# Reordered loads in a two-layer graph attention kernel: rows read into the residual buffer, adjacency blocks issued at other steps

## What was changed

- The rows of graphs 0 and 1 go straight into `xres`, in blocks of four tiles, and their layer norm reads them there; these two graphs no longer use `x_in` and have no second read. Graph 0 has semaphores of its own, `lead_loaded`.
- The first adjacency block of graph 0 is issued after the first four row tiles' `rstd`, the other three after `beta` of the first phase has been broadcast. The blocks of graph 1 are issued at steps 14 and 20 of phase 0 and 1 and 7 of phase 1. In the loop the four blocks of the next graph are issued at step 20 of the layer-1 phase and at steps 0, 5 and 11 of the layer-0 phase, instead of at steps 8, 16, 24 and 31 of the layer-1 phase.
- In the opening GpSimd forms `rstd` for four tiles at once, VectorE instead of ScalarE copies the transposed tiles out of PSUM and sums their columns, seven tiles behind the statistics, and the weights' columns are formed three tiles later.

```diff
@@ -38,8 +38,8 @@
     def __init__(self, p, odd, layer, graph, parity):
         self.p, self.odd, self.layer, self.graph, self.parity = p, odd, layer, graph, parity
         self.prev = self.next = None
-        self.adj_after = None
-        self.first = isinstance(p, int) and p == 0
+        self.adj_at = {}
+        self.x_kept = False
 
 
 def gat_kernel(nc, x, adj, w_l0, a_l0, w_l1, a_l1, out):
@@ -56,6 +56,7 @@
     FV = F + 1
     XS = 4
     GS = 2
+    LAG = 7
 
 
     TILE_AT = {1 + (6 * t) // 5: t for t in range(T)}
@@ -63,7 +64,6 @@
     FACTOR_AT = REDUCE_AT + 1
     EXP_AT = FACTOR_AT + 2
     SPREAD_AT = EXP_AT + 1
-    FREED_AT = {min(NQ * c + NQ, STEPS - 1): c for c in range(NC)}
     HIGH_AT = STEPS - NQ + 4
     REST_AT = HIGH_AT + 2
 
...
@@ -143,6 +143,7 @@
         vconst_made = sem("vconst_made")
         x_loaded = [sem(f"x_loaded{i}") for i in range(XS)]
         adj_loaded = [sem(f"adj_loaded{c}") for c in range(NC)]
+        lead_loaded = [sem(f"lead_loaded{c}") for c in range(NC)]
         res_loaded = [sem(f"res_loaded{c}") for c in range(NC)]
         out_stored = [sem(f"out_stored{c}") for c in range(NC)]
         stats_made = sem("stats_made")
...
@@ -199,6 +201,9 @@
 
             a, b, c = make(0, 0, 0, 0), make(1, 1, 0, 1), make(2, 0, 1, 0)
             a.next, b.prev, b.next, c.prev = b, a, c, b
+            a.x_kept = b.x_kept = True
+            a.adj_at = {14: (1, 1, 0), 20: (1, 1, 1)}
+            b.adj_at = {1: (1, 1, 2), 7: (1, 1, 3)}
             return [a, b]
 
         def middle(r):
@@ -206,7 +211,8 @@
             a, b = make(2 * r, 0, 1, r - 1), make(2 * r + 1, 1, 0, r + 1)
             a.prev, a.next, b.prev = make(2 * r - 1, 1, 0, r), b, a
             b.next = make(2 * r + 2, 0, 1, r)
-            a.adj_after = r + 1
+            a.adj_at = {20: (b.graph, b.parity, 0)}
+            b.adj_at = {0: (b.graph, b.parity, 1), 5: (b.graph, b.parity, 2), 11: (b.graph, b.parity, 3)}
             return [a, b]
 
         def closing():
@@ -242,12 +248,15 @@
                 wait(sp, h_made, j - XS + 1)
                 sp.dma_start(x_in[:, t % XS, :], x_rows[graph, :, t, :]).then_inc(x_loaded[t % XS], 16)
 
+            def residual_after(graph, parity, c):
+                sp.wait_ge(out_stored[c], 16 * (graph - 1))
+                sp.wait_ge(out_made, 16 * (graph - 2) + 4 * c + 4)
+                residual(graph, parity, c)
+
             def residual(graph, parity, c):
-                if not (isinstance(graph, int) and graph < 2):
-                    sp.wait_ge(out_stored[c], 16 * (graph - 1))
-                    sp.wait_ge(out_made, 16 * (graph - 2) + 4 * c + 4)
+                lead = isinstance(graph, int) and graph == 0
                 sp.dma_start(xres[:, parity, TC * c:TC * c + TC, :],
-                             x_rows[graph, :, TC * c:TC * c + TC, :]).then_inc(res_loaded[c], 16)
+                             x_rows[graph, :, TC * c:TC * c + TC, :]).then_inc(lead_loaded[c] if lead else res_loaded[c], 16)
 
             def store(graph, parity, c):
                 sp.wait_ge(out_made, 16 * graph + 4 * c + 4)
@@ -272,15 +281,16 @@
 
             def phase(ph):
                 nxt = ph.next
-                if ph.layer == 0:
+                own = ph.layer == 0 and not ph.x_kept
+                if own:
                     for c in range(NC - 1):
-                        residual(ph.graph, ph.parity, c)
+                        residual_after(ph.graph, ph.parity, c)
                 if ph.prev is not None and ph.prev.layer == 1:
                     store(ph.prev.graph, ph.prev.parity, NC - 1)
-                if ph.layer == 0:
-                    residual(ph.graph, ph.parity, NC - 1)
-                if nxt is not None and nxt.layer == 0:
-                    for t in range(XS if ph.first else 0, T):
+                if own:
+                    residual_after(ph.graph, ph.parity, NC - 1)
+                if nxt is not None and nxt.layer == 0 and not nxt.x_kept:
+                    for t in range(T):
                         x_tile(nxt.p, nxt.graph, t)
                 if ph.layer == 1:
                     store(ph.graph, ph.parity, 0)
@@ -295,13 +305,14 @@
                 if ph.layer == 1 and nxt is not None:
                     store(ph.graph, ph.parity, 2)
 
-            for t in range(T):
-                x_tile(0, 0, t)
-                if t == XS - 1:
-                    weights(0, w_l0, a_l0)
-                    weights(1, w_l1, a_l1)
-            for t in range(XS):
-                x_tile(1, 1, t)
+            residual(0, 0, 0)
+            residual(0, 0, 1)
+            weights(0, w_l0, a_l0)
+            residual(0, 0, 2)
+            residual(0, 0, 3)
+            weights(1, w_l1, a_l1)
+            for c in range(NC):
+                residual(1, 1, c)
             beta(0)
             beta_rest(0)
             program(sp, phase)
@@ -315,7 +326,6 @@
             def adj_load(graph, parity, c):
                 pool.dma_start(adj_t[:, parity, c, :, :], adj[graph, c, :, :, :]).then_inc(adj_loaded[c], 16)
 
-            adj_load(0, 0, 0)
             nc.gpsimd.memset(ones[:], 1.0)
             nc.gpsimd.memset(minus_half[:], -0.5)
             nc.gpsimd.memset(eps[:], EPS)
@@ -326,36 +336,38 @@
                                     pattern=[[-1, P]], channel_multiplier=1).then_inc(consts_made, 1)
             pool.wait_ge(consts_made, 2)
 
-            def tile_rstd(n, t):
+            def tile_rstd(n, t, lot=1):
                 j, q = 16 * n + t, t % 8
-                pool.wait_ge(moments_made, j + 1)
-                wait(pool, h_made, j - 7)
-                col = slice(q, q + 1)
-                nc.gpsimd.tensor_tensor(vareps[:, col], moment[:, q, 1:2], eps[:], ALU.add).then_inc(rstd_steps, 1)
+                pool.wait_ge(moments_made, j + lot)
+                wait(pool, h_made, j + lot - 8)
+                cols = slice(q, q + lot)
+                nc.gpsimd.tensor_tensor(vareps[:, cols], moment[:, cols, 1], eps[:, 0:lot],
+                                        ALU.add).then_inc(rstd_steps, 1)
                 pool.wait_ge(rstd_steps, 4 * j + 1)
-                nc.gpsimd.tensor_tensor(rstd[:, col], vareps[:, col], minus_half[:], ALU.pow).then_inc(rstd_steps, 1)
+                nc.gpsimd.tensor_tensor(rstd[:, cols], vareps[:, cols], minus_half[:, 0:lot],
+                                        ALU.pow).then_inc(rstd_steps, 1)
                 pool.wait_ge(rstd_steps, 4 * j + 2)
-                nc.gpsimd.tensor_tensor(scaled[:, col], moment[:, q, 0:1], rstd[:, col],
+                nc.gpsimd.tensor_tensor(scaled[:, cols], moment[:, cols, 0], rstd[:, cols],
                                         ALU.mult).then_inc(rstd_steps, 1)
                 pool.wait_ge(rstd_steps, 4 * j + 3)
-                nc.gpsimd.tensor_tensor(shift[:, col], zero[:], scaled[:, col], ALU.subtract).then_inc(rstd_steps, 1)
+                nc.gpsimd.tensor_tensor(shift[:, cols], zero[:, 0:lot], scaled[:, cols],
+                                        ALU.subtract).then_inc(rstd_steps, 4 * lot - 3)
 
             def phase(ph):
                 for s in range(STEPS):
                     if ph.next is not None and s in TILE_AT:
                         tile_rstd(ph.next.p, TILE_AT[s])
-                    if ph.adj_after is not None and s in FREED_AT:
-                        c = FREED_AT[s]
-                        pool.wait_ge(g_made, COLS * ph.p + T * c + T)
-                        adj_load(ph.adj_after, ph.parity, c)
-
-            for t in range(T):
-                tile_rstd(0, t)
-                if t % 4 == 3 and t // 4 + 1 < NC:
-                    adj_load(0, 0, t // 4 + 1)
-            for c in range(NC):
-                pool.wait_ge(adj_loaded[c], 16)
-                adj_load(1, 1, c)
+                    if s in ph.adj_at:
+                        wait(pool, g_made, COLS * ph.p + 2 * s + 2)
+                        adj_load(*ph.adj_at[s])
+
+            for t in range(0, T, TC):
+                tile_rstd(0, t, TC)
+                if t == 0:
+                    adj_load(0, 0, 0)
+            pool.wait_ge(beta_in_012, 16)
+            for c in range(1, NC):
+                adj_load(0, 0, c)
             program(pool, phase)
 
 
@@ -390,14 +402,16 @@
                                         g_hi[:, s % GS, :, :].bitcast(F32), ALU.subtract).then_inc(g_lo_made, 1)
 
             def rows_ready(ph, t):
-                if ph.layer == 0:
-                    dve.wait_ge(x_loaded[t % XS], 16 * (T // XS * ph.graph + t // XS + 1))
+                if ph.x_kept:
+                    dve.wait_ge(res_loaded[t // TC] if ph.graph else lead_loaded[t // TC], 16)
+                elif ph.layer == 0:
+                    dve.wait_ge(x_loaded[t % XS], 16 * (T // XS * (ph.graph - 2) + t // XS + 1))
                 else:
                     dve.wait_ge(x1_made, 16 * ph.graph + t + 1)
                 wait(dve, rstd_steps, 4 * (16 * ph.p + t - 7))
 
```

(38 more changed lines are left out.)

## What the kernel has to compute

```python
# layer 0
h = jnp.maximum(_layernorm(x, axis=-1), 0.0)
x = x + _L0_gnn_ref(h, adj, L0_gnn_W, L0_gnn_a)
# layer 1 (its result also goes through elu, inside the reference)
h = jnp.maximum(_layernorm(x, axis=-1), 0.0)
x = x + _L1_gnn_ref(h, adj, L1_gnn_W, L1_gnn_a)
# one layer:
Wh = jnp.einsum('bnf,fo->bno', h, W)
e1, e2 = Wh @ a[:256], Wh @ a[256:]
e = leaky_relu(e1[:, :, None] + e2[:, None, :], 0.2)
attention = softmax(where(adj > 0, e, -big), axis=2)
h_prime = einsum('bij,bjo->bio', attention, Wh)
```

## The kernel as it stood

| what | value |
|---|---|
| median of 3 runs | 2033.93 us (2032.92 to 2033.95) |
| profiled execution: its own time, its span | 2034.09 us, 2032.0 us |
| TensorE matmuls busy | 1844.5 us, 91% |
| VectorE busy | 1723.9 us, 85% |
| ScalarE busy | 1259.1 us, 62% |
| GpSimd busy | 637.7 us, 31% |
| adjacency queue (software), share of 16 DMA engines | 16.6%, 33.56 MB |
| all other transfers (hardware queue) | 10.5%, 68.30 MB |

### Profiler output for the unedited kernel

One profiled execution on the slowest core, in us unless ns is written; L12 is line 12 of the kernel. 1 busy time (PEld: TensorE's weight loads), 2 busy tenths in 40 slices (PEclk: granted clock), 3 DMA queues, 4 the chain that ended last, 5 costly groups with the idle time before them and its releaser, 6 DMA issues.

```text
span 2032.0 us, 44116 instructions
## 1 busy us (share of the span) xinstructions
PE 1844.5 (91%) x13952; PEld 1770.4 (87%) x13952; DVE 1723.9 (85%) x2883; ACT 1259.1 (62%) x3057; POOL 637.7 (31%) x1066
## 2 busy tenths in 40 slices
PE   3279999999998999899998999989999899999997
PEld 2279999999998999888998989979899898999997
DVE  1078989989897998789987898878989789898997
ACT  2355666667575665667655676556856567566754
POOL 2142342505243150432405234142432415244000
PEclk8689999999999999999998999989999899999999
DMA  7850101453024510326012440124401254000100
GB/s 107 110 105 12 64 1 38 66 75 76 1 52 65 89 49 17 59 43 115 22 33 46 57 98 23 34 47 58 105 12 42 45 67 101 2 22 11 43 22 32
DMA packets 63026, 104.84 MB, mean 52 GB/s; under 512 B 4416, under 2 KB 54336, under 8 KB 58688
## 3 DMA queue, kind: packets, MB, share of 16 engines
q0 software_dynamic: 4608, 33.56, 16.6%
q1 hardware_dynamic: 58176, 68.30, 10.5%
HBM read 185.60 MB, written 16.91 MB: 100 GB/s over the span
## 4 chain that ended last, share of the span: by engine, by line
PE 66%; DVE 14%; DMA 8%; issue 7%; ACT 2%; POOL 1%; DVEq 1%; SPq 0%; ACTq 0%; POOLq 0%
PE acc L761 18%; PE acc L763 18%; PE acc L762 18%; PE ps_w L723 10%; DVE g_lo L389 6%; DMA x_in<-in_x 6%; DVE g_full L374 5%; PE ps_h L711 2%; ACT g_hi L623 1%; DMA beta_b<-beta_rows 1%; DMA g_full<-in_L_gnn_a 1%; DVE expy L476 1%; DVE stat L401 1%; DVE v_lo L432 1%; DMA beta_rows<-beta_r 0%
## 5 line engine op out<-in xcount | busy, mean ns | idle before, releaser
L761 PE MATMUL acc<-v_hi,g_hi 128*128 128x258 f32 x4096 | 1214.8, 297 | 124.7 <-DVE g_lo L389 111.4
L763 PE MATMUL acc<-v_hi,g_lo 128*128 128x258 f32 x4096 | 1168.0, 285 | 0.0
L762 PE MATMUL acc<-v_lo,g_hi 128*128 128x258 f32 x4096 | 1166.3, 285 | 0.0
L623 ACT ACTIVATE g_hi<-g_full 128x1024 fp32r<-128x1024 f32 x512 | 541.9, 1058 | 658.6 <-PE acc L763 564.8
L761 PEld LDWEIGHTS acc<-v_hi,g_hi 128*128 128x128 f32 x4096 | 784.3, 191 | 150.6 <-DVE g_lo L389 101.9
L374 DVE SCALAR_TENSOR_TENSOR g_full<-beta_b,r_col,adj_t 128x512 f32<-128x512 f32 x1024 | 738.7, 743 | 105.6 <-DMA x_in<-in_x 54.9
L762 PEld LDWEIGHTS acc<-v_lo,g_hi 128*128 128x128 f32 x4096 | 785.7, 192 | 2.2
L763 PEld LDWEIGHTS acc<-v_hi,g_lo 128*128 128x128 f32 x4096 | 783.8, 191 | 0.0
L389 DVE TENSOR_TENSOR g_lo<-g_full,g_hi 128x1024 fp32r<-128x1024 f32 x512 | 625.0, 1221 | 102.3 <-ACT g_hi L623 95.9
L334 POOL TENSOR_TENSOR vareps<-moment,eps 128x1 f32<-128x1 f32 x256 | 120.7, 472 | 939.6 <-DVE moment L407 933.3
L723 PE MATMUL ps_w<-wcat,hcol 128*128 128x258 f32 x960 | 249.0, 381 | 0.0
(11 more groups left out here) (60 smaller groups left out, 1155.4 us busy)
## 6 DMA issues: line engine op xcount, KB each, us to landing
adj_t<-in_adj POOLq DMA_DIRECT2D x32, 1024.0 KB, 14.1
x_in<-in_x SPq DMA_DIRECT2D x128, 128.0 KB, 2.6
xres<-in_x SPq DMA_DIRECT2D x32, 512.0 KB, 9.8
out_x<-xres SPq DMA_DIRECT2D x32, 512.0 KB, 3.0
beta_b<-beta_rows SPq DMA_DIRECT2D x16, 768.0 KB, 4.6
beta_b<-beta_rows SPq DMA_DIRECT2D x16, 256.0 KB, 3.9
wcat<-in_L_gnn_W SPq DMA_DIRECT2D x2, 256.0 KB, 13.3
g_full<-in_L_gnn_a SPq DMA_DIRECT2D x2, 256.0 KB, 14.1
```

What stands on the lines that cost most here:

```text
L623: nc.scalar.activation(g_hi[:, s % GS, :, :], g_full[:, s % GS, :, :], ACT.Copy).then_inc(g_hi_made, 1)
L761: nc.tensor.matmul(acc[t][:, 0:FW], hi, v_hi[:, kt, :], start=(kt == 0), stop=False)
L762: nc.tensor.matmul(acc[t][:, 0:FW], hi, v_lo[:, kt, :], start=False, stop=False)
L763: ins = nc.tensor.matmul(acc[t][:, 0:FW], lo, v_hi[:, kt, :], start=False, stop=(kt == T - 1))
```

## Forecast, written ahead of the run

The prediction took transfers beside adjacency blocks to bound the opening, TensorE after the change, and late row tiles to stall VectorE in the loop. Sum: 2034 - 50 (opening) - 7 (first phase) - 42 (loop) = 1935 us, range 1912 to 1955.

## Measured

Change in run time: -5.5%.

The changed kernel took 1920.12 us (median of four runs, 1919.56 to 1923.62) against 2033.43 us in the same comparison: ratio 0.945, 95% interval 0.9433 to 0.9466. The profiled execution took 1919.59 us with a span of 1917.9 us, 114.1 us less than before.

A forecast was written before the change was run, and what follows sets the result against it.

The forecast's parts named there:

- The opening: Start to first attention matmul: bound by TensorE's 16 tiles, matmul near 62 us; 50 us saved, 40 to 59.
- Phase 0: First phase, after the first attention matmul: no late row tile any more, about 7 us saved.
- The loop: VectorE's 50.0 us wait before its edge weights for late row tiles: 42 us counted as saved, slack behind each stall.
- VectorE's extra copies: Copies moved to VectorE lie in a stretch where it is mostly idle: nothing added.
- Late blocks as a danger: Loop: 24 blocks each holding VectorE by 5 us would lose 120 us, giving 2055 us; seven or more steps in hand.

## Afterwards

### Why the prediction was right, and where its terms were off

**The main cause.** Transfers that the chain waits for no longer run beside adjacency blocks. In the loop this is shown by one number: with the first block of each round issued at step 8 again, and all else as changed, the kernel took 1978.21 us instead of 1920.12; VectorE stood 58.8 us in six waits for a row tile. The blocks at other steps brought no such wait. In the kernel before, the block at step 16 was issued 2.5 to 3.0 us behind the last row tile, which landed within 2.1 us; and with all four blocks of the changed kernel issued close together, but after the last row tile, the loop kept its pace. So of the 114 us the loop's 52 come from taking one block a round away from the row tiles. With the new order of the adjacency loads alone, put into the kernel before, the loop is as fast as in the changed kernel (116.2 to 117.0 us in the five intervals that had a stall).

**The opening and phase 0** gave about 60 us, and there neither half of the change does it alone. Up to the matmul that turns the second phase's beta, near step 26 of phase 0, the kernel before took 212.0 us; with the new order of adjacency loads alone 190.8; with the rows in large blocks, the batched rstd and VectorE's copies, but the old order, 188.9; with both 151.6. So the halves are worth 21 and 23 us, and together 60. With the order alone, five blocks run in phase 0, and four of them meet the small row tiles of the second graph: one of these took 26.26 us, and VectorE stood 28.2 us in two waits. With the rows alone, the weights land at 33.7 us instead of 14.8 and beta takes 22.2 us, because both still meet blocks. Early direct rows make room for the late blocks.

**The total was right**: 1935 us forecast, 1912 to 1955 as the range, 1920.12 measured. The two large terms, opening and loop, were 8.7 and 9.8 us too small, and the term for phase 0 was 5 us too large. The terms:

- *The opening: 50 us saved by the forecast, 58.7 measured.* The forecast was that 16 tiles on TensorE bound it, from about 19 us, for 17 to 37 us by the clock (a tile was put at 2.3 us or half of it; 16 halves are 18.4 us and not 17), and that 9 us for beta and 7 us for small steps follow. The first projection came at 19.73 us. The tiles took 19.4 us, nearly all at the higher level (2.4 GHz; granted clock 1.00 from 20 to 40 us): from the second tile on a projection took 1.20 and then 0.87 us instead of 1.91. So the weak step was to take the middle of the range for the clock. The kernel before shows a low clock there (0.55 to 0.88 in windows of 12 us from 24 to 72 us), but in a stretch in which TensorE waited again and again for a row tile, and these waits were what the change takes away. Behind the tiles 13.9 us passed instead of 16, which is near by luck: beta's store and broadcast end at 48.92 us, off the chain, and ScalarE's scaling of the values, which ends at 50.71 us, was not in the sum.
- *Phase 0: 7 us forecast, about 2 measured.* The chain of the kernel before has a wait of 7.38 us for a row tile there, and it was booked as lost time. VectorE stood 2.5 us and TensorE about 2 us for it: the length of a transfer on the chain is not the idle time that it causes, since it was under way while others still worked.
- *The loop: 42 us forecast, 51.8 measured.* VectorE's 50.0 us of waiting were cut to 42, because slack was assumed behind each stall. There is none: in the stall at 610 to 620 us of the kernel before VectorE stood 10.12 us and TensorE 7.92 us, and TensorE then started at a granted clock of 0.53 to 0.62. For 3.6 us its matmuls started 0.21 us apart instead of 0.12; I estimate from these starts that this cost 1.6 us more. The five intervals with a stall lost 10.4 us each on average.
- *VectorE's extra copies: 0 forecast.* With the copies put back on ScalarE the time from the landing of the weights to the first attention matmul was 38.9 us, against 38.2 to 40.0 in three runs with the copies on VectorE, so zero was near. The tiles then took 22.7 us instead of 19.4 to 20.8, but began 3.0 us sooner, since they no longer stood behind VectorE's sums of the weights' columns. The total of that run (1928.5 us) is overlaid by a later landing of the weights.
- *Late blocks as a danger.* No wait for an adjacency block shows among VectorE's in the loop: the steps in hand were enough.

**The first round** of the loop had no long stall in the kernel before, though it has one when the block goes back to step 8 in the changed kernel. There the row tile was asked for 0.17 us behind the block, in the later rounds 0.33 to 0.36 us. In the trace's packet records its packets start between 371.68 and 372.70 us, the block's first one at 372.16, and the tile landed in 2.31 us; VectorE then waited 2.4 us for the next tile instead of ten. With the block put back the tile came 0.35 us behind it and took 14.00 us.

**What stays open.** Why 0.17 us behind the block is soon enough and 0.33 us isn't; what the rows in large blocks and the batched rstd bring each by itself; and whether the 8 us by which the kernel with its copies on ScalarE is slower are all due to the weights' landing.

### What to carry to other kernels

Before a large transfer is moved, look for the small ones that are asked for while it runs on another queue: if both share the DMA engines, a small one can take as long as the whole large one (here 13.9 us instead of 2.1), so issue the large one after the last small one, not merely early enough for its own use. Moving it away from one small transfer can push it onto another, as the order of the loads alone did here in phase 0, so make the small ones few and early in the same step. When you book a wait, take the idle time of the engine that bounds the kernel, and add what it loses at a low clock behind it (here about 1.6 us behind 7.92 us).

### What the runs showed of the hardware

- An issue of SyncE can be held: with the old order of the adjacency loads, beside two blocks, the issue of a weight load took 19.78 us instead of 0.70, and everything behind it in SyncE's order waited. In the changed kernel four row loads in a row, the last of them beside the first block, took 16.71 us to issue.
- The opening has no fixed length. With the same loads the last weight transfer landed at 14.63, 14.81, 19.39 or 23.00 us in four profiled executions, and the first attention matmul came at 54.63, 53.04, 58.25 and 62.91 us. Runs of the kernel with the blocks late but close together lay between 1917.91 and 1929.11 us. The packet records bear out that the first adjacency block, issued at 9.3 to 9.6 us, catches the weights' last packets in some executions: up to the block's first packet, at 13.1 to 13.5 us, the other queue starts 200 to 390 packets in a microsecond, beside it mostly 7 to 17, about as many as the block. So the one block that the change leaves in the opening can still cost some 8 us; no run here issues it later.
